# Reordering the ends of both halves, and splitting the recurrence's rounding between ScalarE and VectorE, in a gated recurrent layer

**Profile.** How to read it: one execution, slowest core, us unless ns; L and a number is a source line. 1 busy time by engine, 2 the same in 40 slices (tenths; PEclk the granted TensorE clock), 3 DMA queues, 4 the chain that set the end, 5 groups by cost and what they waited for, 6 DMA issues and landing times.

```text
span 2375.6 us, 31935 instructions; the slowest of 8 cores (2357.6 to 2375.6 us)
## 1 busy us (share of the span) xinstructions
PE 2257.9 (95%) x9744; PEld 1847.5 (78%) x9744; DVE 1256.3 (53%) x1732; ACT 817.8 (34%) x1054; POOL 1629.5 (69%) x838
## 2 busy tenths in 40 slices
PE   4899999999999999999578999999999999999997
PEld 2678888888888888788456888888888888887886
DVE  5665444444454354547656754535444444445475
ACT  5642222222222222367336432232222222224670
POOL 2448987987988898633124498889889888985331
PEclk9899999999999999999798999999999999999999
DMA  5653232222222222535664432222223222225347
GB/s 157 163 134 98 95 101 71 98 80 85 95 87 89 89 89 71 186 107 142 178 221 159 142 107 89 89 89 89 71 89 107 71 94 102 72 84 182 115 134 230
DMA packets 94774, 270.61 MB, mean 114 GB/s; under 512 B 10512, under 2 KB 10640, under 8 KB 94608
## 3 DMA queue, kind: packets, MB, share of 16 engines
q1 hardware_dynamic: 80784, 243.40, 32.3%
q10 hardware_dynamic: 13824, 25.17, 3.0%
HBM read 234.98 MB, written 33.55 MB: 113 GB/s over the span
## 4 chain that ended last, share of the span: by engine, by line
PE 75%; DVE 10%; issue 4%; ACT 4%; DMA 4%; POOL 1%; SPq 0%; DVEq 0%; ACTq 0%; POOLq 0%
PE pg L639 21%; PE pg L641 21%; PE pg L705 16%; PE pg L708 16%; DVE wc L1300 2%; DVE pg L1309 1%; DVE pg L1288 1%; DVE sm L1291 1%; DVE qt L1313 1%; DMA sm<-xT 1%; DMA wp<-wall 1%; DMA msk<-xT 1%; DVE q L1143 0%; ACT bc L774 0%; DMA q<-pcD 0%
## 5 line engine op out<-in xcount | busy, mean ns | idle before, releaser
L639 PE MATMUL pg<-q,bs 128*128 128x512 f32 x2304 | 912.5, 396 | 43.9 <-DVE q L1143 22.8
L641 PE MATMUL pg<-q,bs 128*128 128x512 f32 x2304 | 907.3, 394 | 0.0
L1076 POOL TENSOR_TENSOR bs<-wp,bs 128x1024 fp32r<-128x1024 f32 x160 | 390.3, 2446 | 350.8 <-ACT bs L774 350.8
L639 PEld LDWEIGHTS pg<-q,bs 128*128 128x128 f32 x2304 | 439.2, 191 | 150.5 <-issue 59.8
L641 PEld LDWEIGHTS pg<-q,bs 128*128 128x128 f32 x2304 | 439.8, 191 | 91.4 <-issue 0.8
L1236 DVE SCALAR_TENSOR_TENSOR msk<-pg,selbd,sm 128x512 uint8<-128x512 f32 x192 | 144.2, 751 | 404.5 <-PE pg L641 404.3
L1076 POOL TENSOR_TENSOR bc<-wc,bc 128x1024 fp32r<-128x1024 f32 x128 | 307.2, 2400 | 53.7 <-ACT bc L774 53.7
L774 ACT ACTIVATE bc<-wc 128x1024 fp32r<-128x1024 f32 x128 | 135.7, 1060 | 590.5 <-POOL wc L1089 516.0
L774 ACT ACTIVATE bs<-wp 128x1024 fp32r<-128x1024 f32 x160 | 169.4, 1059 | 487.4 <-POOL wp L1061 436.9
L1061 POOL TENSOR_TENSOR wp<-wp 128x1024 f32<-128x1024 f32 x112 | 266.6, 2403 | 11.0 <-DMA wp<-wall 11.0
L1076 POOL TENSOR_TENSOR bx<-wc,bx 128x1024 fp32r<-128x1024 f32 (+1 forms) x128 | 233.2, 1843 | 0.0
(11 more groups left out here) (149 smaller groups left out, 3221.3 us busy)
## 6 DMA issues: line engine op xcount, KB each, us to landing
wp<-wall SPq DMA_DIRECT2D x200, 512.0 KB, 4.1
wc<-wall SPq DMA_DIRECT2D x128, 512.0 KB, 4.3
wk<-wall SPq DMA_DIRECT2D x24, 512.0 KB, 4.7
ggD<-wp ACTq DMA_DIRECT2D x32, 256.0 KB, 4.0
pcD<-sm SPq DMA_DIRECT2D x16, 512.0 KB, 3.8
gD<-sm ACTq DMA_DIRECT2D x32, 256.0 KB, 3.0
wk<-pcD SPq DMA_DIRECT2D x32, 256.0 KB, 5.2
wk<-ggD SPq DMA_DIRECT2D x32, 256.0 KB, 5.2
```

The costliest lines, as they stand in the source:

```text
L639: tensor.matmul(bank[:, :], w1[:, k * P:(k + 1) * P], x1, start=(k == 0), stop=False)
L641: return tensor.matmul(bank[:, :], w2[:, k * P:(k + 1) * P], x2, start=False, stop=(k == KC - 1))
L1076: gpsimd.tensor_tensor(two, src, f32(one), OP.subtract).then_inc(p_b2, 1)
```

**Timings so far.**

- median of 3 runs: 2379.52 us (2378.52 to 2538.74)
- profiled execution: 2377.41 us
- span of its slowest core: 2375.6 us
- TensorE busy: 2257.9 us (95%)
- VectorE busy: 1256.3 us (53%)
- ScalarE busy: 817.8 us (34%)
- GpSimd busy: 1629.5 us (69%)
- mean granted TensorE clock of that core: 0.978

**Reference program.**

```python
# per core: x is (2048, 1024); all weights are shared
xn = layernorm(x)
gate, xa = split(xn @ w_in.T)                  # 1024 columns each
xc = causal_conv4(xa) * w_conv + b_conv        # depthwise, 4 taps
forget, inp = split(xc @ w_gates + b_gates)
alpha = exp(-8 * softplus(forget_base) * sigmoid(forget))
beta  = sqrt(1 - alpha**2 + 1e-6)
u = beta * sigmoid(inp) * xc
h[t] = alpha[t] * h[t-1] + u[t]                # over 2048 positions
y = gelu(gate) * h
s = y @ w_out.T
logits = (xn @ sel_w.T + sel_b)                # 8 choices per output column
comp   = xn @ comp_w[n].T + comp_b[n]          # n = 0..7
g = silu(comp of the choice with the largest logit, per column)
out = x + s * g
```

**Change tried.** It does the following. (1) Layer norm: the sum of x over the columns is made by GpSimd (`add_x`) in an SBUF tile and no longer by VectorE in PSUM, the copies behind the sums are dropped, and for the third tile GpSimd also subtracts the mean (`center`). Two pieces are split ahead of the reciprocal root of the first tile. (2) The first eight pieces of each half use eight ring slots. (3) TensorE runs pieces together at more places: 4 (first half) and 3 (second half) at the start, 3 at the second tile of the gate pieces, 2 at the start of W20. (4) The columns of xc are made in the order XORD, and the pieces of W20 come as f, f, i, i. (5) Recurrence: GpSimd multiplies beta by xc (`scaled`), so that VectorE makes u in one product; y goes to PSUM banks 6 and 7 by turns, ScalarE rounds it (`round_y1`), and VectorE makes the second part one step later (`round_y2`). The decays of two columns come behind the two f evictions and ahead of the two i evictions. (6) Output: g is loaded into the tiles of q2, x into 16 buffers of which a half uses all, and in the first half the sums of the next tile come behind the third combine.

```diff
...
-PRE = 4
+PRE = (4, 3)
+PREB = 3
+PRE2 = 2
...
-    for _k in range(8):
-        ITEMS.append(("f", _h, _k, 0, (0, 1)))
-        ITEMS.append(("i", _h, _k, 0, (0, 1)))
+    for _k in range(0, 8, 2):
+        ITEMS += [("f", _h, _k, 0, (0, 1)), ("f", _h, _k + 1, 0, (0, 1))]
+        ITEMS += [("i", _h, _k, 0, (0, 1)), ("i", _h, _k + 1, 0, (0, 1))]
...
-        return (u - V0[h]) % NR
+        return u - V0[h] if u - V0[h] < 2 * NR else (u - V0[h]) % NR
...
-BUF_G = [(_q % 4 if _q < 16 else _q % 8) for _q in range(32)]
-BUF_X = [(_q % 6 if _q < 16 else (_q - 16) % 10) for _q in range(32)]
-
-
-def use(buf, q):
-
-    return buf[:q + 1].count(buf[q])
+BUF_X = [(0, 1, 2, 3, 4, 5, 6, 7, 8, 9, 0, 1, 6, 7, 8, 9)[_q] if _q < 16 else _q - 16
+         for _q in range(32)]
+XORD = ((0, 0), (0, 1), (0, 2), (1, 0), (1, 1), (0, 3), (1, 2), (1, 3),
+        (0, 4), (1, 4), (0, 5), (1, 5), (0, 6), (1, 6), (0, 7), (1, 7))
...
+        def split_buf(r):
+            if r < 2:
+                return bs1[r][:, :], bs2[r][:, :]
+            lo = (r - 2 if r < NR else r - NR) * D
+            if r < NR:
+                return bc1[:, lo:lo + D], bc2[:, lo:lo + D]
+            return qt1[:, lo:lo + D], qt2[:, lo:lo + D]
...
+            def load_xc(r):
                 h, q = divmod(r, 16)
-                k, tt = divmod(q, 2)
-                if q >= 2:
-                    sync.wait_ge(v_u, r - 1)
+                if q >= 4:
+                    sync.wait_ge(p_bx, r - 3)
                 else:
                     sync.wait_ge(mm, GEND[W20[h] - 1])
-                sync.dma_start(out=XC(r), in_=tile(pcD, k, 2 * h + tt),
-                               ).then_inc(d_xc[r % 2], 16)
+                sync.dma_start(out=XC(r), in_=tile(pcD, q // 2, 2 * h + q % 2),
...
+            def load_gg(r):
+                h, q = divmod(r, 16)
                 if q >= 2:
                     sync.wait_ge(v_y, r - 1)
                 else:
...
                 last = before(BUF_X, q)
                 if last is not None and last // 16 == h:
-                    sync.wait_ge(d_out[BUF_X[q]], 16 * use(BUF_X, last))
+                    sync.wait_ge(d_out[last % 16 // 2], 32 * (h + 1))
                 elif BUF_X[q] < 2:
...
+                        for q in range(10 + 3 * v, 13 + 3 * v):
+                            load_x(q)
...
                     if v == 22:
-                        load_gates(16 * h + 14)
-                        load_gates(16 * h + 15)
-                        for q in range(16 * h, 16 * h + 4):
-                            load_g(q)
-                            if q % 16 < 2:
-                                load_x(q)
+                        load_x(r)
+                        load_x(r + 1)
+                        for q in range(4):
+                            load_g(r + q)
+                        for q in range(2, 6):
+                            load_x(r + q)
+                        load_gg(r + 14)
+                        load_gg(r + 15)
+                        load_g(r + 4)
+                        load_g(r + 5)
+                    if v == 23:
                         if h == 0:
                             for k in range(KC):
                                 load_hb(2, k)
-                        for q in range(16 * h + 2, 16 * h + 4):
-                            load_x(q)
-                    if v == 23:
-                        factors(h, 2)
+                        for q in range(6, 10):
+                            load_g(r + q)
+                            load_x(r + q)
+                        for q in range(10, 16):
+                            load_g(r + q)
...
             def ln_rows(t):
-                tensor.wait_ge(a_sc, 2 * (t + 1))
-                tensor.matmul(S1P, meanw[:, :], S1S(t), start=True, stop=True).then_inc(t_ln, 1)
+                tensor.wait_ge(p_s1, P_S1[t])
+                if t == 0:
+                    tensor.wait_ge(v_s1, 2)
+                elif t < 3:
+                    tensor.wait_ge(v_cen, 8 * t)
+                else:
+                    tensor.wait_ge(p_cen, 8)
+                tensor.matmul(S1P, meanw[:, :], S1S(), start=True, stop=True).then_inc(t_ln, 1)
+                tensor.wait_ge(v_s2, 7 * (t + 1))
                 tensor.matmul(S2P, meanw[:, :], S2S(t), start=True, stop=True).then_inc(t_ln, 1)
             tensor.wait_ge(p_init, 2)
             ln_rows(0)
             for h in range(2):
-                v = V0[h]
-                if h == 0:
-                    together(0, PRE)
-                    v = PRE
-                for u in range(v, V0[h] + 24):
+                together(V0[h], PRE[h])
+                for u in range(V0[h] + PRE[h], V0[h] + 8):
                     unit(u)
                     if u == V0[h] + 4:
                         ln_rows(2 * h + 1)
+                together(V0[h] + 8, PREB)
+                for u in range(V0[h] + 8 + PREB, V0[h] + 24):
...
+                together(W20[h], PRE2)
+                for u in range(W20[h] + PRE2, W30[h]):
                     unit(u)
                 together(W30[h], PRE3)
                 for u in range(W30[h] + PRE3, W30[h] + 8):
                     unit(u)
-                    if h == 0 and u == W30[h] + PRE3:
+                    if h == 0 and u == W30[h] + 5:
...
-                    for k in range(4):
-                        xc1(h, 0, k)
+                    for tt, k in XORD[:3]:
+                        xc1(h, tt, k)
...
+            def round_y1(r):
+                h, q = divmod(r, 16)
+                scalar.wait_ge(v_y, r + 1)
+                if q == 0:
+                    scalar.wait_ge(mm, GEND[W20[h] - 1])
+                scalar.activation(Y1(q % 2, q // 2), pg[6 + r % 2][:, :], AF.Copy,
+                                  scale=1.0 / S).then_inc(a_y1, 1)
...
             ln_sq(0, 0, KC)
-            ln_copy(0)
             split_b1(0)
+            split_b1(1)
             ln_rstd(0)
             for k in range(KC):
                 ln_x1(0, k)
-                if k < NR - 1:
-                    split_b1(k + 1)
+                if k < 2:
+                    split_b1(k + 2)
...
-                for k in range(KC):
-                    for u in (W20[h] + 2 * k, W20[h] + 2 * k + 1):
-                        evict_gate(u)
-                        split_b1(u + NR)
-                    if k % 2 == 1:
-                        for kk in (k - 1, k):
-                            for tt in range(2):
-                                decay(h, kk, tt)
+                for k in range(0, KC, 2):
+                    u = W20[h] + 2 * k
+                    for i in range(2):
+                        evict_gate(u + i)
+                        split_b1(u + i + NR)
+                        if k > 0:
+                            round_y1(16 * h + 2 * k - 4 + 2 * i)
+                            round_y1(16 * h + 2 * k - 3 + 2 * i)
+                    for kk in (k, k + 1):
+                        for tt in range(2):
+                            decay(h, kk, tt)
+                    for i in range(2, 4):
+                        evict_gate(u + i)
+                        split_b1(u + i + NR)
+                for r in range(16 * h + 12, 16 * h + 16):
+                    round_y1(r)
+                u = W30[h] + NR
                 if h == 0:
-                    ln_sq(2, 0, KC)
-                    ln_copy(2)
-                for m in range(8):
-                    if h == 0 and m == 4:
-                        ln_rstd(2)
-                    if h == 0 and 4 <= m < 7:
-                        for k in range(2 * (m - 4), 8 if m == 6 else 2 * (m - 3)):
-                            ln_x1(2, k)
-                    split_b1(W30[h] + m + NR)
-                    store_out(h, m)
+                    split_b1(u)
+                    ln_sq(2, 0, 3)
+                    split_b1(u + 1)
+                    store_out(0, 0)
+                    split_b1(u + 2)
+                    store_out(0, 1)
+                    store_out(0, 2)
+                    ln_sq(2, 3, KC)
+                    split_b1(u + 3)
+                    store_out(0, 3)
+                    split_b1(u + 4)
+                    store_out(0, 4)
+                    split_b1(u + 5)
+                    store_out(0, 5)
+                    ln_rstd(2)
+                    for k in range(4):
+                        ln_x1(2, k)
+                    split_b1(u + 6)
+                    store_out(0, 6)
+                    for k in range(4, KC):
+                        ln_x1(2, k)
+                    split_b1(u + 7)
+                    store_out(0, 7)
+                else:
+                    for m in range(8):
+                        split_b1(u + m)
+                        store_out(1, m)
...
+            def add_x(t, lo, hi):
+                for k in range(lo, hi):
+                    n = P_S1[t] - (5 if t == 0 else 7) + k
+                    gpsimd.wait_ge(d_hb[8 * (t % 2) + k], 16 * (t // 2 + 1))
+                    if k > 1:
```

(155 more changed lines are left out.)

131 lines of the change are left out of this document (64 added, 67 removed).

**Forecast.** TensorE was taken to bound the kernel. Savings of 38 (boundary), 5 (second end), 12 (start) and 6 (gate starts) made 61 us off 2379.5, so about 2320 us, range 2292 to 2350.

**Outcome.** New time over old: 1.0197, so slower.

The changed kernel takes 2426.44 us (median of 4 runs, 2422.77 to 2430.58) against 2379.52 us before: a ratio of 1.0197, with a 95% interval of 1.0178 to 1.0216. In a second comparison the ratio was 1.0204 (1.0176 to 1.0232). So it is slower by 47 to 49 us, where some 60 us less were forecast. Disturbed runs, as the one of 2538.74 us among the four of the kernel before, are left out of these comparisons.

A forecast was written before the change was run, and what follows sets the result against it.

The forecast's parts named there:

- start: First 120 us: 12 of 58 us lost are saved by GpSimd sums of x, dropped copies, earlier splits and more pieces.
- two gate stages: The two starts of the gate stage, with interleaved columns and two pieces together: 3 us saved each.
- boundary of the halves: 160 us around the boundary: of 67 us lost, 25 to 30 stay and 38 are saved.
- second end: End of the second gate stage: TensorE loses 11 of 40 us, of which only some 5 come back.
- VectorE's step: Recurrence: one step takes 5.39 us; with one product on GpSimd and one rounding on ScalarE, about 4 us stay.
- The danger: Second end: ScalarE waits for steps before its last decays, delaying the third output piece's split; some 5 of 11 us return.
- The case named for the other side: GpSimd's products delay VectorE, ScalarE's waits delay evictions: some 15 us idle per gate stage, boundary gains nothing, 2390 us.
- The clock: The counted TensorE losses include the lower granted clock, 0.85 to 0.93, that idle time brings; no separate size.

**Why the prediction was wrong.**

The main cause of the loss is a ring through ScalarE in the stages of the forget and input gates: a loop of waits whose length sets how often four steps of the recurrence can come. ScalarE rounds y of four recurrence steps, then makes the decays of the next four (12.5 us), and only then evicts the input gate that the next steps need. It takes 39.0 us for four weight pieces; TensorE needs 29. TensorE waits 55.7 us for those evictions, and the stages with the recurrences and outputs take 33.0 us more than before, on cores whose span grew by 32.5 us. With the decays put behind the evictions the loss in time fell from 2.04% to 0.86%; with the rounding given back to VectorE it fell to 0.74%; with both it turned into a gain of 0.31%, the ring took 29.3 us, and TensorE waited for it 0.5 us at most.

The ring is not the whole miss. With both edits the kernel gained some 7 us in time, and 13.7 us of span on cores that never had the granted clock of 0.81, where 61 us were forecast. Term by term, in us saved (medians of such cores; minus is longer than before):

| term of the forecast | forecast | changed kernel | with both edits of the ring |
|---|---|---|---|
| start | 12 | 3.2 | 3 |
| two gate stages | 6 | -24.8 | 12.3 |
| boundary of the halves | 38 | -0.6 | 8 |
| second end | 5 | -10.2 | -5.7 |
| sum | 61 | -32.4 | 18 |

With both edits the other stages took some 4 us more than before.

- **The step that failed first: VectorE's step was priced alone.** The prediction took a step of 5.39 us, took off what moves to GpSimd and ScalarE, and let about 4 us stay. That is right where nothing is waited for: in the changed kernel the u (the input term of the recurrence) of two neighbouring steps starts 3.56 us apart (1096.24 and 1099.80 us). But four steps come back only every 39 us, where before they came back every 29.2 us. A shorter VectorE step was counted as a shorter recurrence, and a longer gate stage was put at nothing. Yet every step now passes through ScalarE twice, for its rounding and for the input gate, in a program whose order puts 12.5 us between the two.
- **The danger was seen and put at the wrong place.** The prediction said that ScalarE waits for steps before its last decays, and charged this to the second end alone, where 5 of 11 us were to come back. It holds for each of the three turns of the ring in a half: the gate stages grew by 12.4 us each, and the second output stage by 10.2 us. The case named for the other side, evictions delayed by ScalarE's waits for y, is what happened. Its 15 us for each gate stage lie between the 12.4 us measured against the kernel before and the 18.4 and 18.7 us measured against the kernel with both edits. But its whole came to 2390 us, still within 2% of before: it had no cost at the output stages, kept the gain at the start, and knew no clock of 0.81. Its other half, GpSimd's new products holding up VectorE, did not show: there VectorE's long waits are for the input gate and for loads of gelu(gate). Slower by over 2% was given 4 chances in 100, and 1.97 and 2.04% were measured. The pieces of the ring were all in the diff: the waits for y of four steps ahead of the decays, the decays ahead of the evictions, and six banks for pieces of two groups each.
- **Order and rounding share the blame.** Before the runs the order of decays and evictions was held to do nearly all of it, with the rounding worth 5 to 15 us. By the ratios the order gives 28 us, the rounding 31 us and both 56 us, each give or take up to 10; by the spans of cores without the clock of 0.81 they give 26.7, 25.6 and 46.2 us. Each owns about half, and neither is a side matter. The order of the weight pieces (forget, forget, input, input) stayed the changed one in every run, so by itself it does not make the loss.
- **The second step that failed: the boundary of the halves.** 38 us of the forecast 61 were to be saved there, the largest term, taken as a share of the 67 us lost in that stretch. The output pieces of the first half and the gate pieces of the third tile together took 139.0 us before and 139.6 us after. The combine steps no longer stand behind the sums: the wait of 16.0 us is gone. But the last recurrence steps come late, and TensorE now waits 11.8 us for GpSimd's sums of the fourth tile, which stand between its splits of weight pieces. With both edits of the ring the same stretch took 130.8 us, a saving of 8 us, so some 30 us of the term were missed for reasons other than the ring. What stood there was again one wait of 10.5 us for the sums, and 11.9 us for the second part of y (core 6); what each is worth was not tested.
- **The second end.** 5 us were to come back, and 10.2 us were lost. Even with both edits the second output stage took 5.7 us more than before, so nearly all that its gate stage had gained was lost again. VectorE waits 13.8 to 16.4 us in that half for loads of gelu(gate), for which it did not wait before; that this is the reason was not tested.
- **The start.** 12 us were to be saved; the first 16 gate pieces took 85.0 us instead of 88.2, so 3 us. TensorE's first wait, for the statistics, is 19.3 us instead of 18.4: moving the adds to GpSimd and dropping the copies did not bring the statistics forward.
- **The starts of the gate stage.** 3 us each were expected from interleaved columns and two pieces together. With the ring out of the way the stage took 118.3 us against 124.3, which is 6 us in each half; the runs don't tell how much of it is the start.
- **The clock.** The forecast counted the clock lost to idle time, and had no term for a granted clock of 0.81. In the changed kernel six of eight cores ran at it from about 68 to 231 us, but for 4 to 10 us at 0.50 around 80 us, and again for much of some 160 us around the boundary, while TensorE was busy without a break in long parts of these stretches. In one execution cores without it had a median span of 2400.2 us, and the one that set the time, which had it, 2421.9 us. The profiled execution of the kernel before shows none. That the change brings it on is not shown: kernels with either edit undone, or both, show it on some cores too, and on another chip the kernel before had a mean granted clock of 0.85 on one die and took 2603.65 us.

**What to carry to other kernels.**

When work moves from a busy engine to one with time to spare, draw the ring: which of that engine's instructions now wait for the step, and what stands behind them in its fixed order that the next step needs. If the ring is longer than the bounding engine's work for the same pieces, the spare time is worth nothing; here ScalarE was busy 34% of the span and still made the loop. Evict what frees banks and starts the next step first, and put long work that only the step after next needs behind it; here that was worth about half of the loss, and the other half came from not sending each step through the second engine. Ask the same of a stretch with much idle time: a wait taken away gives back only what the next wait behind it leaves.

**What was not expected of the hardware.**

- A third granted clock stands in the trace, 0.81, between the two levels of 1.2 GHz (0.50) and 2.4 GHz (1.00). On core 0 of the changed kernel it lasted from 88 to 231 us in one piece; from 120 to 160 us 154 matmuls ran there, and 178 on core 2, which stood at 1.00. Cores 0, 1 and 4 to 7 had it, cores 2 and 3 did not, in the same execution. The Trainium skill, page "TensorE: Matmul & The Clock Gate", section "Seeing it yourself", names such a state, a clock of 13/16 by a peak-current limit. The trace agrees with the level. The page says that it takes the whole die; here two cores of die 0 had it and two had not, and all eight then ran the matmuls of the Strassen steps for over 800 us at 1.00. So the measurement decides, and what sets it off stays open.
- An SBUF product of VectorE took 2.88 us instead of 0.69, and a scan 3.17 instead of 1.28, while GpSimd made splits of 2.8 to 2.85 us each, in the kernel with most loads of gelu(gate) left out. The Trainium skill, page "SBUF — State Buffer", section "Who interferes with whom", says that a VectorE instruction with two SBUF inputs contends with a GpSimd instruction that reads SBUF, and calls the port pair that they share an exclusive lock. The trace agrees: both kinds have two SBUF inputs, and the lengthening, 2.19 and 1.89 us, is less than one split. In one turn of the ring four VectorE instructions ran 7.5 us longer in all, and 9.3 us of waits for loads were gone; by these numbers that is why leaving out the loads shortened the ring by 2 us only.
